# Attention and feed-forward layer on eight cores: PSUM banks dealt out anew, and one step of four heads in place of two of two

### What does this kernel compute?

```python
# per core: x is 512 tokens x 128, H = 16 heads of DH = 8
xn = layernorm(x)
zn = (xn - mean(xn)) / sqrt(var(xn) + 1e-5) * ln_w + ln_b
q, k, v = split_heads(zn @ W_qkv + b_qkv)            # 16 heads, 512 x 8 each
attn = softmax(q @ k.T / sqrt(8))                    # 16 x 512 x 512
att = xn + concat_heads(attn @ v) @ W_proj + b_proj
xr, xk = (mu * xn + (1 - mu) * shift_by_one_token(xn) for mu in (mu_r, mu_k))
ffn = sigmoid(xr @ W_r) * (square(relu(xk @ W_k)) @ W_v)
out = x + att + ffn
```

### Which lines change?

The eight banks are dealt out anew: A is banks 1 to 3 (was 0 to 2), B is 5 to 7 (was 3 to 5), O is bank 4 (was 6), J is bank 0 (was 7). J now lies beside A. The last group's 16 pairs, before in four steps of three and two of two, are now in steps of three, four, three, three and three, five steps instead of six. The step of four, step 16, takes banks 0 to 3 and waits for `ffn`, the last read of J by the feed-forward part. The last step moves from banks 2 to 5 to banks 1 to 4, so it now covers O and its scores wait for the third group's heads to be turned; the products with `v` of the last 128 queries go to bank 5 instead of O. `times_v(13)` follows step 19's scores instead of step 20's, and `times_v(14)` and `times_v(15)` follow the last step as before. Early in the kernel, the second half of the first `k` product goes to bank 0, so the wait for its last reader moves from step 1's scores to the "qk" job.

```diff
-A, B = 0, TRIO
+A, B = 1, TRIO + 2
+WIDE_STEP = 16
-SIZES = 14 * (TRIO,) + (2,) + 4 * (TRIO,) + (2, 2, GH)
+SIZES = 14 * (TRIO,) + (2, TRIO, GH) + 3 * (TRIO,) + (GH,)
...
-    11: (7,), 12: ("ffn_r",), 13: (8,), 14: ("ffn_v",), 15: (9,), 16: (10,), 17: (11,), 18: (12,), 20: (13,), 21: (14, 15),
+    11: (7,), 12: ("ffn_r",), 13: (8,), 14: ("ffn_v",), 15: (9,), 16: (10,), 17: (11,), 18: (12,), 19: (13,), 20: (14, 15),
...
-        O, J = 2 * TRIO, 2 * TRIO + 1
+        O, J = TRIO + 1, 0
+        REST = B
         Q0 = (GH, GH + 1)
-        K_BANK = (J, TRIO)
+        K_BANK = (2 * TRIO + 1, J)
         V_BANK = O
-        Y_BANK = (GH, GH + 1)
-        COUNT_BANK = 0
+        Y_BANK = (B + 1, B + 2)
+        COUNT_BANK = 1
...
         def step_bank(m):
-            return 2 if m == LAST else (A, B)[m % 2]
+            return J if m == WIDE_STEP else (A, B)[m % 2]
...
             def scores(m):
                 pe.wait_ge(s_probs, m + 1)
-                if m == 1:
-                    pe.wait_ge(s_k_pair, 2)
                 first = step_bank(m)
+                if m == WIDE_STEP:
+                    pe.wait_ge(s_ffn, 1)
                 if m == LAST:
+                    pe.wait_ge(s_o, NG - 1)
...
             def last_tile_times_v(kt):
-                if kt == 0:
-                    pe.wait_ge(s_o, NG - 1)
...
-                    mm = nc.tensor.matmul(bank[CW * j:CW * (j + 1), O, 0:P], v_sb[:, kt, GH * (NG - 1) + j, :],
+                    mm = nc.tensor.matmul(bank[CW * j:CW * (j + 1), REST, 0:P], v_sb[:, kt, GH * (NG - 1) + j, :],
...
                 elif name == "qk":
                     pe.wait_ge(s_w_second, 1)
-                    pe.wait_ge(s_probs, 2)
+                    pe.wait_ge(s_k_pair, 2)
...
-            heads_turned(NG - 1, O, rest, pv_done(NG * NT + NT - 1))
+            heads_turned(NG - 1, REST, rest, pv_done(NG * NT + NT - 1))
```

### What does the profiler show before the change?

The page is one execution under the profiler, slowest core; times in us unless marked ns, Lnnn a source line. Parts: engine busy times, 40 slices in busy tenths (PEclk is TensorE's granted clock), DMA queues, the critical chain, the costliest instruction groups (busy, mean ns, idle before and its releaser), DMA issues.

```text
span 45.7 us, 889 instructions; the slowest of 8 cores (44.9 to 45.7 us)
## 1 busy us (share of the span) xinstructions
PE 39.9 (87%) x330; PEld 17.7 (39%) x330; DVE 27.1 (59%) x79; ACT 33.9 (74%) x33; POOL 17.4 (38%) x28
## 2 busy tenths in 40 slices
PE   3999089995999999999999999998999979889710
PEld 3998057532752111251223118265112224177400
DVE  0017976599879999269899749504700920099430
ACT  3810044669799999999999999999999898940400
POOL 3992740499998699600000069860000000000000
DMA  0392667200000000000000000000000000000032
GB/s 0 90 182 73 33 83 261 88 0 0 0 0 0 14 0 0 0 0 0 0 7 0 0 0 0 0 0 0 14 0 0 0 0 0 0 0 0 0 151 79
DMA packets 1011, 1.23 MB, mean 27 GB/s; under 512 B 112, under 2 KB 880, under 8 KB 1008
## 3 DMA queue, kind: packets, MB, share of 16 engines
q1 hardware_dynamic: 1008, 1.19, 12.1%
HBM read 0.93 MB, written 0.26 MB: 26 GB/s over the span
## 4 chain that ended last, share of the span: by engine, by line
ACT 48%; PE 28%; DMA 7%; issue 5%; DVE 4%; POOL 2%; SPq 1%; ACTq 0%; DVEq 0%
ACT probs L383 41%; PE bank L466 8%; DMA cols_z_sb<-cols_z 7%; PE bank L451 4%; ACT probs L392 3%; PE bank L481 3%; PE bank L534 2%; PE bank L531 2%; PE bank L475 2%; ACT probs L375 2%; PE bank L562 2%; POOL rstd L319 2%; PE bank L420 2%; ACT gate L387 2%; PE bank L526 1%
## 5 line engine op out<-in xcount | busy, mean ns | idle before, releaser
L383 ACT ACTIVATE probs<-bank 128x1536 f32<-128x1536 f32 (+3 forms) x21 | 25.9, 1360 | 0.5 <-PE bank L451 0.3
L466 PE MATMUL bank<-probs,v_sb 128*32 128x512 f32 (+1 forms) x128 | 16.0, 577 | 0.0
L451 PE MATMUL bank<-q_st,k_st 32*128 32x512 f16 (+1 forms) x60 | 7.9, 370 | 0.4 <-ACT probs L383 0.2
L451 PEld LDWEIGHTS bank<-q_st,k_st 32*128 32x128 f16 x60 | 2.1, 90 | 13.8 <-ACT probs L383 11.6
L651 DVE STREAM_TRANSPOSE o_T<-bank 128x512 f32<-128x512 f32 (+2 forms) x5 | 3.0, 601 | 7.4 <-PE bank L466 7.4
L516 PE MATMUL bank<-const-float32-0.0 128*128 128x128 f32 x22 | 4.3, 367 | 0.8 <-PEq L858 0.8
L516 PEld LDWEIGHTS bank<-const-float32-0.0 128*128 128x128 f32 x22 | 4.1, 282 | 0.7 <-issue 0.7
L347 POOL TENSOR_TENSOR k_act<-k_relu 128x512 f32<-128x512 f32 x1 | 1.0, 1041 | 7.7 <-DVE k_relu L747 7.7
L466 PEld LDWEIGHTS bank<-probs,v_sb 128*32 128x32 f32 x128 | 2.6, 108 | 3.4 <-issue 3.3
L365 ACT ACTIVATE zn_T<-bank,cols_z_sb 128x128 f32<-128x128 f32 x2 | 0.9, 458 | 3.0 <-PE bank L526 3.0
L336 POOL TENSOR_SCALAR xn<-cols_z_sb,mean_var,rstd 128x128 f32<-128x128 f32 x4 | 3.1, 786 | 0.0
(11 more groups left out here) (83 smaller groups left out, 55.0 us busy)
## 6 DMA issues: line engine op xcount, KB each, us to landing
w_sb<-w_rest SPq DMA_DIRECT2D x1, 384.0 KB, 4.3
out<-y_sb SPq DMA_DIRECT2D x1, 192.0 KB, 1.9
cols_z_sb<-cols_z SPq DMA_DIRECT2D x1, 136.0 KB, 2.5
cols_z_sb<-cols_z SPq DMA_DIRECT2D x1, 128.0 KB, 3.2
w_pair_sb<-w_first SPq DMA_DIRECT2D x1, 128.0 KB, 3.4
row_sb<-rows SPq DMA_DIRECT2D x1, 128.0 KB, 4.3
out<-y_sb SPq DMA_DIRECT2D x1, 64.0 KB, 1.7
```

Source lines behind the costliest of these rows:

```text
L383: nc.scalar.activation(probs[:, at:at + n, wide], bank[:, first:first + n, wide], ACT.Exp, scale=EXP_SCALE, bias=-SHIFT).then_inc(s_probs, 1)
L451: mm = nc.tensor.matmul(bank[:, first + i, wide], k_st[own, g, tile(kt)], q_st[own, g, wide], start=True, stop=True)
L466: mm = nc.tensor.matmul(bank[CW * j:CW * (j + 1), at, wide], v_sb[:, kt, GH * g + j, :], probs[:, slot(GH * u + j), wide], start=kt == 0, ...
```

### How long did it take before?

| | before |
|---|---|
| time, median of 3 runs | 47.62 us (47.49 to 47.63) |
| profiled execution: its time | 47.5 us |
| profiled execution: span of its slowest core (core 1) | 45.7 us (cores 44.9 to 45.7) |
| granted TensorE clock, share of full speed | 0.995 to 1.000 on all cores |
| TensorE busy | 39.9 us (87%) |
| ScalarE busy | 33.9 us (74%) |
| VectorE busy | 27.1 us (59%) |
| chain of waits, ScalarE line 383 | 41% of the span |
| chain of waits, TensorE line 466 | 8% of the span |

### Did it help?

The kernel now needs 1.5% less time.

| | before | after |
|---|---|---|
| time, median of five | 47.62 us (47.41 to 47.63) | 46.99 us (46.78 to 47.03, and one of 49.62) |
| ratio | | 0.985 (95% interval 0.981 to 0.988) |
| profiled execution: its time | 47.5 us | 46.99 us |
| profiled execution: span of its slowest core | 45.7 us (core 1) | 45.2 us (core 3) |
| TensorE busy | 39.9 us | 40.1 us |

What follows compares the result with a forecast made beforehand. The start of the last step's exponentials, with ScalarE and TensorE almost level, was taken to set the time; ScalarE free at 38.18 and scores ending near 38.20 meant starting 0.28 us sooner. Forecast: 47.62 less 0.26, 47.36 us, range 47.1 to 47.7.

Steps and rivals of the forecast that it cites:

- The step that failed: TensorE before the last scores: matmuls unchanged, only 0.24 us idle before the second step of two goes; scores end near 38.20.
- the sum: Terms for the last exponentials' start: ScalarE free at 38.18 us, TensorE's last scores ending near 38.20 instead of 38.44.
- The second step that failed: ScalarE before the last step: two 768-column instructions become one of 1536, saving 0.16 us, so free at 38.18, not 38.34.
- The new waits: Waits for the feed-forward result (written by 32.21 us, step 16's scores at 32.80) and third group's heads, claimed idle.
- The up to 0.1 us allowed: Step of four: its fourth score matmul ends the scores about 0.1 us later, perhaps giving back up to 0.1 us.
- The early bank moves: Bank moves early in the kernel: they exchange waits that end together, priced at zero.
- The way to end slower: Wide step holds banks longer; TensorE idles before step 18, ScalarE before the last step: 0.2 us more, 47.8 us.
- The wait that the forecast counted on: TensorE's 0.24 us idle before the second step of two, whose banks ScalarE still held; claimed to go.

### Why was the prediction wrong in size?

**The direction and the place were right.** It was said that the start of the last step's exponentials sets the time and that everything behind it stays. That start came 0.58 us sooner within the core (8.64 to 8.06 us after step 13's exponentials), and what is behind it nearly kept its length: the second store left 5.09 us after it instead of 5.13. The forecast was 0.28 us sooner for the start and 0.26 us for the time; the 0.02 us between them were not explained, nor why the exponentials should start 0.05 us after the last scores when the kernel before shows 0.09. Both are small beside the miss.

**The step that failed: "On TensorE the matmuls stay the same in number and width", and so only its idle time of 0.24 us goes.** The products with v and the score matmuls are the same in number, but their cost is not. The heads of one step lie in different 32-row strips of TensorE and run side by side, so the chain of waits shows 0.27 us for a pass of scores with four heads and 0.27 us with three; with the products with v of unit 13 (one key tile of four heads) moved ahead in the kernel before, a pass of two showed 0.27 us too. What costs is the pass, the scores of one step together, and the change takes one away. The main cause of the gain is this: a whole step fewer stands between TensorE and the last scores, and between the start of step 19's scores and the start of the products behind the scores it now needs 0.27 us instead of 0.84. Those 0.57 us are the pass (0.27 us) and the wait behind it for ScalarE's banks (0.30 us, of which the sum had only the 0.24 us marked idle). The Trainium skill, TensorEngine Tiling (Array Packing), Key Properties, says that different tiles can load weights and multiply in parallel; the trace agrees, with 0.27 us for three and for four.

With one pass put back on TensorE and nothing else changed, the scores took 0.16 us more and the last exponentials started 0.16 to 0.18 us later; the median of the eight cores' spans rose from 44.5 to 44.7 us. It is less than the 0.27 us of the pass removed; the one put back stood right behind another pass, the one removed behind products with v. With the moved banks but the old six steps that median was 45.1 us, as before the change (45.15 us), and the last exponentials started after 8.63 us, as before. So runs show that the step of four is needed for the 0.57 us and that TensorE's time counts in the kernel after; the split into 0.27 and 0.30 us is read from the two traces.

**The second step that failed: ScalarE would be free only at 38.18 us, because one instruction less saves it 0.16 us.** This capped the forecast, and the cap was not there. "ScalarE runs its eight ordinary steps back to back" was read from a merged row of 8.45 us without marked gaps. The chain before shows what the merged row hides: ScalarE's step 18 starts at 35.78 us, just after its scores ended at 35.70. ScalarE was following TensorE. In both kernels, and on all eight cores, the last exponentials start 0.11 us after the last scores end. The merged row became 0.38 us shorter (8.45 to 8.07 us), not 0.16, because TensorE fed it faster. With the exponentials of the step of four split into two instructions again, the last exponentials started after 8.07 instead of 8.06 us: the number of instructions is worth nothing. The price of 0.16 us was too high even on ScalarE itself, where the split cost 0.05 us. Split back to back, the first half's successor began 0.71 us after it (33.41 to 34.12), not 0.808 us. The Trainium skill, ScalarE: Activation LUTs, section "What ACT_TABLE_LOAD costs", says that ACTIVATEs back to back overlap by about 93 ns; 0.81 less 0.71 us agrees with that.

**The new waits are idle, as said.** The feed-forward result is written at 32.28 us (31.59 plus 0.69), and step 16's scores begin at 32.87. The up to 0.1 us allowed for the later scores of the step of four never came, since its pass took 0.27 us like one of three.

**The early bank moves are worth zero, as said.** With the banks moved and the old steps, the median of the eight cores' spans was 45.1 us, against 45.15, and what little that kernel gained, 0.05 us at the second store, lies behind the last exponentials.

**The way to end slower did not happen.** It had TensorE idle before step 18; the chain after has TensorE without a gap from step 15's scores to the last ones.

**The wait that the forecast counted on is worth nothing by itself.** In the kernel before, with only the products of unit 13 moved ahead of the second step of two, TensorE's idle time was gone and the last scores ended 0.33 us sooner, but the time stayed (ratio 1.003, 0.998 to 1.009). ScalarE idled 0.24 us for the scores of the second step of two and then needed 0.71 us before it could start the last step, which came 8.68 us after step 13's exponentials. The exponentials of that extra step stood in the way, and ScalarE set the start of the last step. The change removes the step on both engines, and there the last exponentials again start 0.11 us after the last scores. That the 0.30 us went together with the pass follows from the two traces; a kernel that brings back the wait without the pass was not run.

Of the measured 0.63 us, 0.57 us are seen in this one place and about 0.05 us between the last exponentials and the stores, where the products with v of the last 128 queries start 1.50 instead of 1.59 us after the last exponentials. The kernel with the old steps on the new banks has those 0.05 us too, so they belong to the banks or the moved wait for the third group's heads; which of the two was not separated.

### What carries over to other kernels?

Where matmuls of few rows run side by side, price a stage by its passes, not by its matmuls: filling a pass from three heads to four cost TensorE nothing here. A wait that one engine loses is no gain until the other engine can follow. A row of one engine without marked gaps does not show that this engine sets the pace; look whether its instructions start just after their operands' ends. A sum of two engines' savings is no bound unless each was shown to be a limit by itself.

### What did the runs show of the hardware?

Behind products with v, a pass of scores of 384 columns took TensorE 0.27 us with two, three or four heads of 32 rows each; the same three banks written twice in a row took 0.43 us, so a pass right behind another one added 0.16 us. The exponentials of a step started 0.10 to 0.11 us after the profile's end of its last score matmul, which is a modelled end, wherever ScalarE was waiting for it. On ScalarE an instruction of 768 columns lasts 0.81 us alone, yet the next one started 0.71 us after its start (37.08 to 37.79 us, in the kernel with the wait alone taken away), and no idle time is marked between two instructions that are 1.05 us apart and last 1.13 us each (35.85 and 36.90 us in the kernel after).
